# Moving sums, products and banks in the order of a graph layer's step, prologue and last group

## The diff under test

POOL's second-level sum of q (`square_blocks`) is placed ahead of x1's power in each step. In the prologue the G product and the first quarter of the V product move ahead of the softmax, S of group 0 goes to bank 4, VectorE's degrees and w1_lo move ahead of the dots, g_scale ahead of x1_bias, and xt_lo of group 1 goes from VectorE to POOL. In the last group W2's sums stand in banks 2, 3, 0, 1 instead of 2, 3, 4, 5, the waits ahead of W2 are others, the last C2 product goes to banks 4 and 5, VectorE computes the second half of q1 and q itself, and the low parts of h are interleaved otherwise with the statistics of the group before.

```diff
-        LAST_BANK = (2, 3, 4, 5)
+        LAST_BANK = (2, 3, 0, 1)
+        ps_first_s = ps[:, 4, :].rearrange("p (g n) -> p g n", g=GR)
+        ps_end = ps[:, 4:6, :].rearrange("p a (b d) -> p (a b) d", d=D)
...
             def g_product(n):
                 pe.wait_ge(s["rr_ready"], n.n + 1)
-                pe.wait_ge(s["wrow_ready"], n.n + 1)
+                if n.n:
+                    pe.wait_ge(s["wrow_ready"], n.n + 1)
...
             def w2_last(g):
+                pe.wait_ge(s["f_ready"], g.n * GR)
+                pe.wait_ge(s["prow_ready"], g.n + 1)
                 for hc in range(HC):
                     if hc == HC - 1:
+                        pe.wait_ge(s["h_ready"], g.n * HC + HC)
                         q_transposes(g, ps_last_q)
                     pe.wait_ge(s["h_lo_ready"], g.n * HC + hc + 1)
-                    if hc == 0:
-                        pe.wait_ge(s["h_ready"], g.n * HC + 2)
...
             t_product(first)
-            s_product(first)
+            g_product(first)
+            s_product(first, ps_first_s)
+            pe.wait_ge(s["wv_lo_ready"], 1)
+            v_product(first, (0,))
             w_transpose(first)
-            g_product(first)
-            pe.wait_ge(s["wv_lo_ready"], 1)
+            v_product(first, (1, 2, 3))
             p_transpose(first)
-            v_product(first)
             w2_beta()
             w2_mean()
...
             w1_product(end, ALL)
-            pe.wait_ge(s["ssq_ready"], NG - 1)
-            pe.wait_ge(s["h_ready"], NG * HC)
             w2_last(end)
             for ks in HALVES:
-                c2_product(end, ks, ps_v)
+                c2_product(end, ks, ps_end)
...
+            xt_high(Group(0, 1))
             act.wait_ge(s["w2beta_done"], 1)
             nc.scalar.mul(cbeta[:], ps[:, 5, 0:D], 0.5).then_inc(s["cbeta_ready"], 1)
-            xt_high(Group(0, 1))
...
+            def square_last(g):
+                dve.wait_ge(s["sq_ready"], g.n * 2 + 2)
+                V.tensor_tensor(q1[:, 1, :], sq[:, 2, :], sq[:, 3, :], ALU.add).then_inc(s["q1_ready"], 1)
+                dve.wait_ge(s["q1_ready"], g.n * 2 + 2)
+                V.tensor_tensor(q[:], q1[:, 0, :], q1[:, 1, :], ALU.add).then_inc(s["q_ready"], 1)
...
             incidence(first)
-            dve.wait_ge(s["mrow_loaded"], 16)
-            dots(first)
-            softmax_max(first)
-            softmax_scale(first)
             degrees(first)
             dve.wait_ge(s["w1_hi_ready"], 1)
             V.tensor_tensor(w1_lo[:], w1_raw, w1_hi[:].bitcast(F32), ALU.subtract).then_inc(s["w1_lo_ready"], 1)
+            dve.wait_ge(s["mrow_loaded"], 16)
+            dots(first, ps_first_s)
+            softmax_max(first)
+            softmax_scale(first)
             for ks in HALVES:
                 residual(first, ks)
                 x1_stats(first, ks)
             x1_aggregate(first)
-            xt_low(Group(0, 1))
+            g_scale(first)
             x1_bias(first)
...
-            g_scale(first)
...
-            hidden_low(end, 0)
+            hidden_low(end, 2)
             final_aggregate(Group(0, NG - 2))
-            for hc in range(1, HC):
-                hidden_low(end, hc)
+            hidden_low(end, 3)
+            square_last(end)
             final_bias(Group(0, NG - 2))
             square_sums(end, ps_last_q)
...
                 square_pair(g, 1)
+                square_blocks(g)
                 x1_rstd(n)
-                square_blocks(g)
                 if m:
                     masked_adj(m)
...
+            pool.wait_ge(s["xt_hi_ready"], 2)
+            Q.tensor_tensor(xt_lo[:], xt_in[:, 1], xt_hi[:].bitcast(F32), ALU.subtract).then_inc(s["xt_lo_ready"], 1)
             x1_rstd(first)
...
-            for half in range(2):
-                square_pair(end, half)
-            square_blocks(end)
+            square_pair(end, 0)
```

More of the change, by code:

```diff
@@ L278, in w2_mean @@
                 pe.wait_ge(s["w2g_ready"], 1)
+                pe.wait_ge(s["w_ready"], 1)
                 for hc in range(HC):
@@ L302, in t_product, with s_product @@
                 mm.then_inc(s["t_done"], 1)
-            def s_product(n):
+            def s_product(n, o):
                 pe.wait_ge(s["tt_ready"], n.n + 1)
@@ L308, in s_product @@
                     for c in range(DC):
-                        mm = nc.tensor.matmul(ps_s[:, k, :], tt[:, c, k * N:(k + 1) * N],
+                        mm = nc.tensor.matmul(o[:, k, :], tt[:, c, k * N:(k + 1) * N],
                                               xt_in[:, n.par, c, k * N:(k + 1) * N], start=c == 0, stop=c == DC - 1)
@@ L328, in p_transpose, with v_product @@
                 nc.tensor.transpose(ps_p, p_row[:], ident[0:GR, 0:GR]).then_inc(s["pcol_done"], 1)
-            def v_product(n):
-                for k in range(GR):
+            def v_product(n, ks=ALL):
+                for k in ks:
                     for c in range(DC):
@@ L402, in step @@
                 z_product(g)
-                s_product(n)
+                s_product(n, ps_s)
                 if last:
@@ L606, in g_scale, with dots @@
                 V.tensor_tensor(gp[:, n.par], ps_g[:, :, 0:N], dn_rows[:].rearrange("p n g -> p g n"), ALU.mult).then_inc(s["gp_ready"], 1)
-            def dots(n):
+            def dots(n, o=ps_s):
                 dve.wait_ge(s["am_ready"], n.n + 1)
@@ L611, in dots @@
                 for k in range(GR):
-                    ins = V.tensor_tensor_reduce(dot_junk[:, k, :], ps_s[:, k, :], am[:, k, :], 1.0, 0.0, ALU.mult, ALU.add,
+                    ins = V.tensor_tensor_reduce(dot_junk[:, k, :], o[:, k, :], am[:, k, :], 1.0, 0.0, ALU.mult, ALU.add,
                                                  w_col[:, k:k + 1])
@@ L806, in _ @@
             final_sum(Group(0, NG - 2), ALL, ps_v, Group(0, NG - 4))
+            hidden_low(end, 0)
+            hidden_low(end, 1)
             final_stats(Group(0, NG - 2))
-            hidden_low(end, 0)
+            hidden_low(end, 2)
             final_aggregate(Group(0, NG - 2))
-            for hc in range(1, HC):
-                hidden_low(end, hc)
+            hidden_low(end, 3)
+            square_last(end)
             final_bias(Group(0, NG - 2))
@@ L818, in _ @@
             for ks in HALVES:
-                final_sum(end, ks, ps_v, Group(0, NG - 3))
+                final_sum(end, ks, ps_end, Group(0, NG - 3))
                 final_stats(end, ks)
```

## The program it belongs to

```python
# attention, per graph
q, k = split(X @ Wqk);  v = X @ Wv
w = 1/16 * mask * sum_d(q * (adj @ (k * mask)))
x = layernorm(x + softmax(w) * v)
# hypergraph convolutions, H = (adj != 0)
def hypergraph_conv(x, adj, W, b):
    H = (adj != 0).astype(x.dtype)
    w = adj.reshape(N, -1)[:, :C]
    xw = einsum('ncd,hd->nch', x, W)
    Dn = inverse(einsum('nce,ne->nc', H, w))
    Be = inverse(H.sum(axis=1))
    m = Be[:, :, None] * einsum('nce,nch->neh', H, xw)
    return Dn[:, :, None] * einsum('nce,neh->nch', H, m) + b
h = relu(hypergraph_conv(x, adj, W1, b1))      # 512 hidden features
h = layer_norm(h, gamma, beta)
x = layernorm(x + (hypergraph_conv(h, adj, W2, b2) + x))
```

## The kernel as it stood

| | |
|---|---|
| median of 3 runs | 448.48 us (446.55 to 451.11) |
| profiled execution, its own time | 450.2 us |
| its span in the trace | 448.4 us |
| granted clock of TensorE, mean | 0.981 |
| busy: TensorE (PE) | 405.7 us, 90% |
| busy: VectorE (DVE) | 344.3 us, 77% |
| busy: ScalarE (ACT) | 258.3 us, 58% |
| busy: GpSimd (POOL) | 216.7 us, 48% |

### Its profile

One profiled execution on the slowest core, in us unless ns is written; L12 is line 12 of the kernel. 1 busy time (PEld: TensorE's weight loads), 2 busy tenths in 40 slices (PEclk: granted clock), 3 DMA queues, 4 the chain that ended last, 5 costly groups with the idle time before them and its releaser, 6 DMA issues. The chain is left out here.

```text
span 448.4 us, 7783 instructions
## 1 busy us (share of the span) xinstructions
PE 405.7 (90%) x2644; PEld 363.0 (81%) x2644; DVE 344.3 (77%) x1082; ACT 258.3 (58%) x456; POOL 216.7 (48%) x175
## 2 busy tenths in 40 slices
PE   7689998998989899998989899897998989899873
PEld 6568888897888888888888789787898888888771
DVE  2365879697887879787887979787697887879665
ACT  3347455575747556574846557573475747555662
POOL 1433636355554645456363635636255554635352
PEclk9989999999999999999999999997999999999997
DMA  8620506141241515023161514225122241511102
GB/s 269 238 72 3 185 2 187 49 113 76 68 168 48 188 49 174 15 106 131 48 187 48 185 53 107 82 54 183 48 104 87 71 166 47 142 48 25 47 1 94
DMA packets 19487, 44.48 MB, mean 99 GB/s; under 512 B 4340, under 2 KB 4468, under 8 KB 19444
## 3 DMA queue, kind: packets, MB, share of 16 engines
q1 hardware_dynamic: 19160, 43.20, 29.4%
q10 hardware_dynamic: 288, 0.79, 0.5%
HBM read 35.56 MB, written 8.42 MB: 98 GB/s over the span
## 5 line engine op out<-in xcount | busy, mean ns | idle before, releaser
L260 PE MATMUL ps<-w_hi,h_lo 128*128 128x258 f32 x256 | 74.6, 291 | 1.4 <-issue 1.4
L260 PE MATMUL ps<-w_hi,h_hi 128*128 128x258 f32 x256 | 73.4, 287 | 0.0
L260 PE MATMUL ps<-w_lo,h_hi 128*128 128x258 f32 x256 | 72.9, 285 | 0.0
L668 DVE TENSOR_TENSOR h_lo<-h,h_hi 128x512 fp32r<-128x512 f32 x64 | 59.6, 932 | 15.8 <-ACT h_hi L477 15.6
L860 POOL TENSOR_TENSOR base<-x,b_half 128x1024 f32<-128x1024 f32 x16 | 38.8, 2424 | 62.7 <-DVE f L704 62.7
L474 ACT ACTIVATE h<-ps,vec_cols 128x512 f32<-128x512 f32 x64 | 43.5, 679 | 32.3 <-PE ps L260 31.3
L865 POOL TENSOR_TENSOR q<-sq 128x512 f32<-128x512 f32 x32 | 45.8, 1432 | 30.1 <-ACT sq L481 30.1
L493 ACT ACTIVATE x<-r,nmr,rstd 128x256 f32<-128x256 f32 x64 | 33.3, 591 | 39.8 <-DVE nmr L657 39.8
L260 PE MATMUL ps<-zt_hi,w_lo 128*128 128x512 f32 x128 | 55.8, 436 | 0.0
L260 PE MATMUL ps<-zt_hi,w_hi 128*128 128x512 f32 x128 | 50.9, 398 | 0.0
L260 PE MATMUL ps<-zt_lo,w_hi 128*128 128x512 f32 x128 | 50.6, 395 | 0.0
(11 more groups left out here) (101 smaller groups left out, 1034.9 us busy)
## 6 DMA issues: line engine op xcount, KB each, us to landing
xt_in<-in_xt SPq DMA_DIRECT2D x16, 512.0 KB, 7.4
x_in<-in_x SPq DMA_DIRECT2D x16, 512.0 KB, 7.0
out_x<-y SPq DMA_DIRECT2D x15, 512.0 KB, 2.6
at_in<-in_adj_t SPq DMA_DIRECT2D x16, 256.0 KB, 5.1
a_in<-in_adj SPq DMA_DIRECT2D x16, 256.0 KB, 5.3
mask_in<-in_nodemask SPq DMA_DIRECT2D x16, 256.0 KB, 6.0
dn_rows<-dn_dram SPq DMA_DIRECT2D x16, 256.0 KB, 4.6
f<-in_w_t SPq DMA_DIRECT2D x2, 512.0 KB, 9.3
```

Source lines behind the costliest of these rows:

```text
L260: mm = nc.tensor.matmul(o, w[a], m[b], start=first and j == 0, stop=last and j == 2)
L668: V.tensor_tensor(h_lo[:, hc, :], h[:, hc, :], h_hi[:, hc, :].bitcast(F32), ALU.subtract).then_inc(s["h_lo_ready"], 1)
```

## A guess before measuring

TensorE was taken as the loop's busy engine, visibly waiting each step for POOL's q. Gains of 10.5 (loop), 1 (step before the last group), 2 (prologue) and 1.4 us (last group) made 15 us: 433.5 us, range 427 to 441.

## On the chip

The kernel now needs 6.3% less time.

The kernel after takes 420.87 us (median of 4 runs, 419.08 to 421.63), the kernel before beside it 448.55 us. The ratio is 0.9374 (95% interval 0.9317 to 0.9432): 27.7 us less, where 15 us were forecast. The forecast's range ended at 427 us.

What follows compares the result with a forecast made beforehand.

Steps and rivals of the forecast that it cites:

- q fits into the idle time ahead of the power: Loop step: POOL idled 2.17 us before x1's power, q takes 1.26 us, so TensorE's 1.5 us wait for q ends.
- The adjacency product takes q's place behind the power and holds VectorE up, so that a step gains 0.75 us: Loop: the product delays nmr about as long as q did; a step gains 0.75 us, not 1.5; 14 steps give 10.5 us.
- The step before the last group gains 1 us: Step before the last group: no adjacency product stands behind the power, so nmr comes at once; about 1 us.
- The last group's new order gains 1.4 us: Last group: W2 no longer waits for all of h, and q's end on VectorE roughly keeps up; 1.4 us.
- The prologue gains 2 us: Prologue: r1 starts nearly 2 us sooner, POOL takes xt_lo; 2 us, mostly TensorE's wait for W2's centred rows ending earlier.
- The way to the slower side, q beside r1 (x plus the weighted V product) holding VectorE up: Loop: q delays VectorE by 1.26 us, net 0.5 us lost in each of 14 steps; about 451 us; chance of slower 0.04.

## Review

### Why the prediction had the direction, but only half of the gain

**The main cause.** Moving POOL's last sum of q (squares of the hidden features) ahead of the power -1/2 of x1's norm ended TensorE's wait for q (22.8 us in 15 waits). TensorE's next product, T, needs xt_lo, the low part of the next group's x, which VectorE makes right behind nmr, a small operation that needs the power. In 12 of 14 loop steps POOL's next operation, the adjacency product, was still waiting for its mask when the power ended, so that nmr and xt_lo started first and took their shortest times. Such a step took 24.0 us instead of 25.75. With the sum of q put back in the changed kernel it took 443.5 us instead of 420.9; with the sum alone moved in the kernel before it took 434.0 us instead of 449.1.

**q fits into the idle time ahead of the power: right.** The power's wait for ve, its input, fell from 2.17 to 0.80 us; q ended before ve came.

**The adjacency product takes q's place behind the power and holds VectorE up, so that a step gains 0.75 us: the step that failed.** The hold-up itself was right and almost rightly sized: in the two steps in which the mask had landed, a step took 25.11 us, a gain of 0.64 us. What was wrong is that the product would be free to start. In the kernel after it waited for the mask's transfer in 12 of 14 steps, 0.17 to 1.39 us; nmr then takes 0.16 us, and the step gains 1.74 us. With the mask loaded early, so that it was there in every step, the kernel took 433.9 us. With the mask early and the product held back behind xt_lo by a semaphore it took 419.8 us: the 14 us between these two runs are this one term. That the run with the early mask came so near to the forecast 433.5 us is in part luck: its steps gained 0.65 us each, 9.1 us in all instead of the 10.5 forecast, the last group's new order gained next to nothing instead of 1.4, and between the profiled executions 3.8 us came from disturbed steps of the kernel before, which no forecast had counted.

The kernel before could have warned of it, but not told the share. There the sum of q kept POOL busy for another 1.26 us behind the power, and the mask landed in that time or shortly before it. Two of its steps, with the landing of each load (KB, us from issue to landing) behind it:

```profile
121.97 0.42 SPq L184 DMA_DIRECT2D mask_in<-in_nodemask  x1
...
126.20 1.02 POOL L855 TENSOR_TENSOR rstd<-ve,neg_half 128x4 f32<-128x4 f32 x1 [2.17 <-DVE ve L653]
127.19 1.26 POOL L871 TENSOR_TENSOR q<-q 128x512 f32<-128x512 f32 x1
128.41 2.36 POOL L850 TENSOR_TENSOR am<-a_in,mask_in 128x512 f32<-128x512 f32 x1
```

```profile
mask_in<-in_nodemask SPq DMA_DIRECT2D x1, 256.0 KB, 6.3
```

```profile
224.83 0.42 SPq L184 DMA_DIRECT2D mask_in<-in_nodemask  x1
...
228.86 1.02 POOL L855 TENSOR_TENSOR rstd<-ve,neg_half 128x4 f32<-128x4 f32 x1 [2.18 <-DVE ve L653]
229.86 1.26 POOL L871 TENSOR_TENSOR q<-q 128x512 f32<-128x512 f32 x1
...
231.08 2.35 POOL L850 TENSOR_TENSOR am<-a_in,mask_in 128x512 f32<-128x512 f32 x1
```

```profile
mask_in<-in_nodemask SPq DMA_DIRECT2D x1, 256.0 KB, 4.9
```

In the first, 121.97 + 6.3 is 128.3 us, 1.0 us behind the power's end at 127.2; in the second, 224.83 + 4.9 is 229.7 us, 0.2 us ahead of the power's end at 229.9. Of the 14 loop steps of the kernel before, the mask landed behind the power's end in 6 (0.2 to 1.0 us) and ahead of it in 8. That no wait for the mask stood there in the trace meant only that POOL had come later than the mask.

**The step before the last group gains 1 us: right.** From the last nmr to the Z product, TensorE's first that takes x1, it took 2.9 us instead of 4.0; with the sum of q put back it took 4.0 again.

**The last group's new order gains 1.4 us: wrong, it gained about 0.1 us.** W2, the second layer's product with its weights, did start without its wait of 1.4 us, but TensorE then waited 1.39 us for q, now VectorE's: the wait had only moved. From that Z product to the last C2 product, the final sum over edges, it took 19.85 us instead of 19.96. Another 0.5 us stands behind it, where that C2 product was shorter. The kernel before and the kernel after:

```profile
438.19 3.39 PE L397 MATMUL ps<-u,gp 128*128 128x256 f32 x8 [1.92 <-DVE u L694]
```

```profile
408.79 2.02 PE L402 MATMUL ps<-u,gp 128*128 128x256 f32 x8 [1.92 <-DVE u L705]
```

The granted clock was 0.50 (1.2 GHz) from 439 to 442 us in the kernel before, and 1.00 (2.4 GHz) all through this product in the kernel after. It isn't the new order that gave these 0.5 us: with the new order kept and the sum of q put back the product took 3.47 us, and with the old order and the sum of q moved 2.77 us.

**The prologue gains 2 us: right**, 2.3 us at the nmr of group 0. But one pair of traces sizes this poorly: with the new prologue that nmr came at 24.8 to 25.4 us in four traces, with the old one at 27.1 and 29.8 us in two. TensorE's wait for W2's centred rows ended earlier, as forecast, at 26.2 us instead of 28.5; it was no shorter for that (2.7 us instead of 2.2), as the work ahead of it was earlier too.

**The way to the slower side, q beside r1 (x plus the weighted V product) holding VectorE up, didn't happen.** The two of r1's operations that ran beside q, each with one of its inputs in PSUM, took 0.87 us together, as they had without it.

**Who holds whom.** In the runs, a VectorE operation with two inputs in SBUF was held for as long as a POOL sum or product that had started first ran beside it (nmr 1.22 to 1.27 us instead of 0.16, xt_lo 2.33 instead of 1.22), and when xt_lo came first, a POOL product that started within 0.3 us behind it took 2.1 to 2.3 us instead of 1.3. The Trainium skill, "SBUF — State Buffer", section "Who interferes with whom", states that a VectorE instruction with two SBUF inputs contends with a GpSimd instruction that reads SBUF, and that "Issue order, not op shape, decides who blocks"; this trace agrees, and here the order was set by a transfer's landing.

### What to carry to other kernels

When an instruction moves up to a freed place, look at everything that it waits for, transfers too: each load's issue time plus its own time to landing, step by step and not by the median, shows a wait that the old order had hidden. And where POOL and VectorE meet ahead of the critical product, don't leave it to a transfer's luck which comes first. With the sum of q alone moved, where it was left to luck, four runs lay between 429.2 and 436.0 us. With the load early and a semaphore that holds POOL's product back, every step but the first was short, and four runs lay within 0.6 us. With the load early alone every step was long.

### What the runs showed of the hardware that I had not expected

An earlier load made a kernel 13 us slower (420.9 to 433.9 us), with no transfer in the way of another: only POOL started sooner.

In the profiled kernel before the tenth loop step took 27.13 us: POOL's first-level sum started just ahead of VectorE's h_lo (the low part of the hidden features), which then took 1.75 us instead of 0.68. TensorE's wait for q, right behind this step, grew to 2.90 us, and then the four transposes took 1.12 us instead of 0.66. From its timeline:

```profile
298.27 1.29 POOL L865 TENSOR_TENSOR q<-sq 128x512 f32<-128x512 f32 x1 [1.24 <-ACT sq L481]
298.35 1.75 DVE L668 TENSOR_TENSOR h_lo<-h,h_hi 128x512 fp32r<-128x512 f32 x1
...
309.79 1.12 PE L376 MATMUL ps<-ident,q 128*128 128x128 f32 x4 [2.90 <-POOL q L871]
```

The same two steps, and a part of the second, in the view by windows (busy us of PE, PEld, DVE, ACT and POOL with counts, granted clock, share of DMA, GB/s):

```profile
281.40:308.50 27.10, 24.23 (x162) 21.83 (x162) 22.54 (x67) 15.79 (x28) 13.08 (x11) 1.00 0.35 105
308.50:337.00 28.50, 27.04 (x162) 24.34 (x162) 21.27 (x68) 15.88 (x28) 13.42 (x12) 0.88 0.21 77
```

```profile
309.00:315.00 6.00, 5.21 (x21) 4.82 (x22) 3.37 (x9) 2.71 (x6) 3.19 (x3) 0.50 0.04 16
```

The granted clock fell from 1.00 (2.4 GHz) to 0.50 (1.2 GHz) at 309 us, while TensorE stood idle in this wait of 2.90 us, and was back at 1.00 from 316 us; the second step took 28.46 us. So in this trace the two steps took 1.4 and 2.7 us longer than the usual 25.75 us. The second loss doesn't always follow: with the sum of q alone moved, the tenth step had the same collision (h_lo 1.77 us, the step 26.46 us), TensorE then waited 2.10 us for xt_lo, the clock stayed at 1.00, and the next step took 25.08 us, no more than its kind. None of the other four traces, all with the new prologue, has this collision; whether the new prologue prevents it wasn't tested. Whether the other runs of the kernel before had such a step too, their times don't tell.
